# A graph layer's head by pairs of tiles, and its message bias moved behind the product

## What was changed

The LayerNorm, the transposes, the evacuation of `h` and conv1 go by four pairs of tiles instead of two halves, with four transpose banks. The message bias is no longer a product: ScalarE copies the product out without ReLU, VectorE adds the bias (loaded as 128 rows) in two operations behind the first conv2 sum, and ScalarE applies ReLU in place before the exponentials. On the load queues the first weights go ahead of the last pair of x, and the bias goes behind the adjacency. The tiles are shared between ScalarE and VectorE in a new way (ScalarE normalizes 1 and 5, before it had 2, 3 and 7), and there are fewer warm-up products.

```diff
-WARM_UP, WARM_STATS, WARM_VAR, WARM_RSTD = 13, 1, 1, 2
+WARM_UP, WARM_STATS, WARM_VAR, WARM_RSTD, WARM_H = 10, 1, 1, 1, 1
-        B_TRANS, B_CONV1, B_MSG, B_SE, B_WARM = (0, 1), (2, 3), (4, 5), 6, 7
+        B_TRANS, B_CONV1, B_MSG, B_SE, B_WARM = (0, 1, 6, 7), (2, 3), (4, 5), 6, 5
 # SyncE queue
-            for g in (0, 2):
-                at = slice(g * GROUP, (g + 1) * GROUP)
-                sp.dma_start(xt[:, at], x_tok[:, at]).then_inc(s_x[g], 16)
+            sp.dma_start(xt[:, pair_tiles(0)], x_tok[:, pair_tiles(0)]).then_inc(s_x[0], 16)
             sp.dma_start(first_sb[:], first).then_inc(s_first, 16)
+            sp.dma_start(xt[:, pair_tiles(3)], x_tok[:, pair_tiles(3)]).then_inc(s_x[3], 16)
             sp.dma_start(w2_raw[:], w2).then_inc(s_w2, 16)
...
             sp.dma_start(mask[:], mask_t).then_inc(s_mask, 16)
+            sp.dma_start(bias_m[:], bias_rows).then_inc(s_row, 16)
 # GpSimd
-            for k in range(2):
-                at = half_tiles(k)
-                pool.wait_ge(var_done, k + 1)
-                pool.tensor_tensor(rstd[:, at], var_eps[:, at], minus_half1[:, at], ALU.pow).then_inc(rstd_done, 1)
+            for p in range(3):
+                norm_power(p)
             pool.wait_ge(affine_chain, 1)
             pool.tensor_tensor(scale_c[:], tmp_c[:], minus_half[:, 0:2], ALU.pow).then_inc(scale_pow, 1)
+            norm_power(3)
 # ScalarE
-            for g in (1, 3):
+            for g in (1, 2):
...
-            act.wait_ge(brow_zero, 1)
-            act.dma_start(brow[0:2], bias_rows).then_inc(s_row, 16)
...
-                act.activation(msg[:, half_tiles(q)], message_lot(q), ACT.Relu).then_inc(ms_act, 1)
+                act.activation(msg[:, half_tiles(q)], message_lot(q), ACT.Copy).then_inc(ms_act, 1)
...
             act.activation(wg_hi[:, CON:AGG + 1], wg_raw[:, CON:AGG + 1], ACT.Copy).then_inc(wg_hi_done, 1)
+            for q in range(2):
+                act.wait_ge(mb_done, q + 1)
+                act.activation(msg[:, half_tiles(q)], msg[:, half_tiles(q)], ACT.Relu).then_inc(relu_done, 1)
             for b in range(CORE_B):
                 affinity(b)
 # VectorE
             norm_stats(0)
+            norm_moments(0)
             norm_stats(1)
-            norm_moments(0)
-            norm_stats(2)
-            norm_stats(3)
             norm_moments(1)
             dve.wait_ge(rstd_done, 1)
             norm_apply(0)
-            norm_apply(1)
-            dve.wait_ge(s_row, 16)
-            dve.tensor_copy(brow_hi[:], brow[:]).then_inc(brow_hi_done, 1)
-            dve.wait_ge(brow_hi_done, 1)
-            dve.tensor_scalar(brow_low_row[:], brow_hi[:].bitcast(f32), ident[:, 1:2], None, ALU.mult)\
-                .then_inc(brow_low_done, 1)
-            dve.wait_ge(brow_low_done, 1)
-            dve.tensor_tensor(brow_parts[:], brow[:], brow_low_row[:], ALU.subtract).then_inc(bias_set, 1)
+            norm_stats(2)
+            norm_moments(2)
+            dve.wait_ge(rstd_done, 2)
+            norm_apply(2)
+            norm_apply(3)
             dve.wait_ge(s_first, 16)
...
-            dve.wait_ge(rstd_done, 2)
-            for t in (4, 5, 6):
-                norm_apply(t)
+            norm_stats(3)
+            norm_moments(3)
+            dve.wait_ge(rstd_done, 3)
+            norm_apply(4)
             dve.wait_ge(scale_pow, 1)
...
+            dve.wait_ge(rstd_done, 4)
+            norm_apply(6)
+            norm_apply(7)
 
             h_hi_part(0)
+            dve.wait_ge(pad_set, 1)
+            dve.wait_ge(c1_act, 1)
+            dve.tensor_tensor(dif0[:], shifted(c1[:, 0], UC), twice(c1[:, 1, :, 0:UC]), ALU.subtract).then_inc(d0_done, 1)
             h_lo_part(0)
-            h_hi_part(1)
...
+            h_hi_part(1)
             h_lo_part(1)
...
+            dve.wait_ge(s_row, 16)
+            for q in range(2):
+                dve.wait_ge(ms_act, q + 1)
+                dve.tensor_tensor(msg[:, half_tiles(q)], msg[:, half_tiles(q)],
+                                  bias_m[:].unsqueeze(1).to_broadcast([P, HALF_TILES, P]), ALU.add).then_inc(mb_done, 1)
             dve.wait_ge(s_mask, 16)
 # TensorE
-            transpose_x(0, 2)
-            pe.wait_ge(ones_r_set, 1)
-            pe.wait_ge(bias_set, 1)
-            for q in range(2):
-                message_bias(q)
+            transpose_x(0, 1, 1)
+            warm(WARM_H)
             pe.wait_ge(s_first, 16)
             conv1(0)
-            transpose_x(1, 1)
-            for q in range(2):
-                messages(q, 0)
+            transpose_x(1, 3, 0)
+            messages(0, 0)
             conv1(1)
+            transpose_x(2, 4, 2)
+            messages(1, 0)
+            conv1(2)
+            transpose_x(3, 6, 0)
+            messages(0, 1)
+            conv1(3)
             space_points()
-            for q in range(2):
-                messages(q, 1)
+            messages(1, 1)
```

More of the change, by code:

```diff
@@ L61, in gnn_layer @@
         wse_sb, vcol = first_sb[:, 2 * P:2 * P + FEAT], first_sb[:, 2 * P + FEAT:FIRST]
-        brow, brow_hi, brow_low_row = sb("brow", [P, P]), sb("brow_hi", [P, P], f32r), sb("brow_low_row", [P, P])
-        brow_parts, ones_r = sb("brow_parts", [P, P], f32r), sb("ones_r", [P, P], f32r)
+        bias_m = sb("bias_m", [P, P])
         p_own, p_sum = sb("p_own", [P, QB]), sb("p_sum", [P, 2 * QB])
@@ L110, in gnn_layer @@
             sem(n) for n in ("s_first", "s_row", "s_w2", "s_wg", "s_mask", "s_res"))
-        pool_chain, ident_set, half_set, ones_set, ones_r_set, pad_set = (
-            sem(n) for n in ("pool_chain", "ident_set", "half_set", "ones_set", "ones_r_set", "pad_set"))
+        pool_chain, ident_set, half_set, ones_set, pad_set = (
+            sem(n) for n in ("pool_chain", "ident_set", "half_set", "ones_set", "pad_set"))
         rows_done, minus_rows_done, twice_rows_done, base_f_done = (
@@ L139, in gnn_layer @@
                              "cand_done"))
-        rh_done, brow_zero, brow_hi_done, brow_low_done, bias_set, e_done, nk_done, y_done = (
-            sem(n) for n in ("rh_done", "brow_zero", "brow_hi_done", "brow_low_done", "bias_set", "e_done", "nk_done",
-                             "y_done"))
+        rh_done, mb_done, relu_done, e_done, nk_done, y_done = (
+            sem(n) for n in ("rh_done", "mb_done", "relu_done", "e_done", "nk_done", "y_done"))
         def halves(k):
@@ L148, in half_tiles, with pair_tiles, pair_tokens @@
             return slice(k * HALF_TILES, (k + 1) * HALF_TILES)
+        def pair_tiles(p):
+            return slice(GROUP * p, GROUP * (p + 1))
+        def pair_tokens(p):
+            return slice(GROUP * P * p, GROUP * P * (p + 1))
         def shifted(x, n):
@@ L211, in _, with norm_power @@
             pool.wait_ge(half_set, 1)
-            for k in range(2):
-                at = half_tiles(k)
-                pool.wait_ge(var_done, k + 1)
+            def norm_power(p):
+                at = pair_tiles(p)
+                pool.wait_ge(var_done, p + 1)
                 pool.tensor_tensor(rstd[:, at], var_eps[:, at], minus_half1[:, at], ALU.pow).then_inc(rstd_done, 1)
+            for p in range(3):
+                norm_power(p)
             pool.wait_ge(affine_chain, 1)
             pool.tensor_tensor(scale_c[:], tmp_c[:], minus_half[:, 0:2], ALU.pow).then_inc(scale_pow, 1)
+            norm_power(3)
             pool.wait_ge(s_first, 16)
@@ L227, in _ @@
         def _(act):
-            for g in (1, 3):
-                at = slice(g * GROUP, (g + 1) * GROUP)
-                act.dma_start(xt[:, at], x_tok[:, at]).then_inc(s_x[g], 16)
-            act.wait_ge(brow_zero, 1)
-            act.dma_start(brow[0:2], bias_rows).then_inc(s_row, 16)
+            for g in (1, 2):
+                act.dma_start(xt[:, pair_tiles(g)], x_tok[:, pair_tiles(g)]).then_inc(s_x[g], 16)
             def centre(t):
@@ L239, in scaled, with h_evac @@
                 act.activation(xt[:, t], xt[:, t], ACT.Copy, scale=rstd[:, t]).then_inc(xa_done, 1)
-            def h_evac(k):
-                act.wait_ge(tr_done, k + 1)
-                act.activation(h[:, halves(k)], bank[B_TRANS[k]][:], ACT.Relu).then_inc(h_done, 1)
+            def h_evac(p):
+                act.wait_ge(tr_done, p + 1)
+                act.activation(h[:, pair_tokens(p)], bank[B_TRANS[p]][:, 0:GROUP * P], ACT.Relu).then_inc(h_done, 1)
             def conv1_evac(k):
@@ L286, in _ @@
             act.wait_ge(mean_done, 1)
-            centre(2)
-            centre(3)
+            centre(1)
             act.wait_ge(rstd_done, 1)
[L290 to L293, removed]
+            scaled(1, 1)
             h_evac(0)
-            act.wait_ge(rstd_done, 2)
-            scaled(7, 3)
+            act.wait_ge(mean_done, 3)
+            centre(5)
             h_evac(1)
+            act.wait_ge(rstd_done, 3)
+            scaled(5, 2)
+            h_evac(2)
             act.wait_ge(affine_chain, 6)
@@ L300, in _ @@
             conv1_evac(0)
+            h_evac(3)
```

(45 more changed lines are left out.)

## What the kernel has to compute

```python
h = relu(layernorm(x))                       # x: 32 x 256 x 128
# gnn layer on h, weights 128 wide:
c = relu(bn1(conv1d(h, conv1_w)))            # kernel 1
c = bn2(conv1d(c, conv2_w, pad=8))           # kernel 17
x_conv = relu(c + h)
s = h @ w_se.T + b_se                        # 3 points
dist = sq[:, :, None] + sq[:, None, :] - 2 * s @ s.T     # sq = sum(s * s)
A = exp(-dist) * adj
msg = relu(h @ w_msg.T + b_msg)
x_nmp = A @ msg
gi = concat(x_conv, x_nmp) @ w_ih.T + b_ih
gh = h @ w_hh.T + b_hh
r, z = sigmoid(gi_r + gh_r), sigmoid(gi_z + gh_z)
n = tanh(gi_n + r * gh_n)
out = x + (1 - z) * n + z * h
```

## Where the time went without the edit

| what | before |
|---|---|
| time of the runs | 54.25 us (53.75 to 54.38) |
| the profiled execution's own time | 54.41 us |
| its span (slowest core, 6) | 52.4 us |
| spans of the eight cores | 51.6 to 52.4 us |
| granted TensorE clock, by core | 0.977 to 1.000 |
| TensorE matmul busy | 45.3 us (87%) |
| VectorE busy | 40.4 us (77%) |
| ScalarE busy | 25.0 us (48%) |
| GpSimd busy | 4.7 us (9%) |

### One profiled run, no edit

One profiled execution on the slowest core, in us unless ns is written; L12 is line 12 of the kernel. 1 busy time (PEld: TensorE's weight loads), 2 busy tenths in 40 slices (PEclk: granted clock), 3 DMA queues, 4 the chain that ended last, 5 costly groups with the idle time before them and its releaser, 6 DMA issues.

```text
span 52.4 us, 777 instructions; the slowest of 8 cores (51.6 to 52.4 us)
## 1 busy us (share of the span) xinstructions
PE 45.3 (87%) x273; PEld 38.7 (74%) x273; DVE 40.4 (77%) x98; ACT 25.0 (48%) x44; POOL 4.7 (9%) x14
## 2 busy tenths in 40 slices
PE   2999935899999999999999999999999999997000
PEld 2999913584698888899987999988876687896000
DVE  3238199999999999999940799999694959889820
ACT  0360623536899994899102930081308040875100
POOL 4300708820000000000000000000000000000000
PEclk9999999999999999999999999999999999999999
DMA  0496899963999000000000000000000000000441
GB/s 0 150 243 41 252 286 292 286 246 87 394 407 328 28 0 0 0 0 0 0 0 0 0 0 0 13 0 0 0 0 0 0 0 0 0 0 0 167 174 59
DMA packets 1735, 4.52 MB, mean 86 GB/s; under 512 B 194, under 2 KB 1092, under 8 KB 1476
## 3 DMA queue, kind: packets, MB, share of 16 engines
q1 hardware_dynamic: 1440, 4.22, 25.9%
q10 hardware_dynamic: 292, 0.26, 1.5%
HBM read 3.96 MB, written 0.52 MB: 86 GB/s over the span
## 4 chain that ended last, share of the span: by engine, by line
PE 59%; DVE 15%; DMA 10%; ACT 5%; issue 5%; SPq 1%; DVEq 0%
PE bank L592 28%; PE bank L597 18%; DMA xt<-x_tok 10%; PE bank L626 4%; PE bank L616 3%; DVE cand L411 3%; PE bank L653 2%; DVE stats L354 2%; DVE xc L534 1%; DVE base L527 1%; ACT cand L278 1%; DVE xc_lo L540 1%; DVE tr L400 1%; PE bank L619 1%; ACT xc_hi L256 1%
## 5 line engine op out<-in xcount | busy, mean ns | idle before, releaser
L602 PE MATMUL bank<-ones 128*128 128x128 f32 x34 | 5.9, 353 | 1.0 <-DVE ones L419 1.0
L602 PEld LDWEIGHTS bank<-ones 128*128 128x128 f32 x34 | 5.7, 263 | 1.1 <-DVE ones L419 1.0
L388 DVE TENSOR_TENSOR mask<-bank,mask 128x512 f32<-128x512 f32 x4 | 2.5, 683 | 2.4 <-ACT bank L252 2.4
L354 DVE BATCH_NORM_STATS2 stats<-xt 128x6 f32<-128x128 f32 x8 | 1.7, 281 | 3.0 <-DMA xt<-x_tok 3.0
L592 PE MATMUL bank<-xa_hi,wa_hi 128*128 128x256 f32 x14 | 4.0, 285 | 0.0
L256 ACT ACTIVATE xc_hi<-xc 128x512 fp32r<-128x512 f32 x2 | 1.3, 631 | 5.7 <-DVE xc L534 5.7
L592 PE MATMUL bank<-xa_lo,wa_hi 128*128 128x256 f32 x14 | 4.0, 285 | 0.0
L592 PE MATMUL bank<-xa_hi,wa_lo 128*128 128x256 f32 x14 | 4.0, 284 | 0.0
L597 PE MATMUL bank<-dif,w_sum 128*128 128x256 f32 x16 | 3.8, 379 | 0.0
L252 ACT ACTIVATE bank<-bank 128x512 f32<-128x512 f32 x4 | 2.1, 589 | 3.4 <-PE bank L653 3.4
L597 PE MATMUL bank<-mask,msg 128*128 128x256 f32 x16 | 3.6, 379 | 0.0
(11 more groups left out here) (127 smaller groups left out, 120.6 us busy)
## 6 DMA issues: line engine op xcount, KB each, us to landing
w_raw<-w SPq DMA_DIRECT2D x1, 1088.0 KB, 9.2
mask<-mask_t SPq DMA_DIRECT2D x1, 1024.0 KB, 4.8
wg_raw<-wg SPq DMA_DIRECT2D x1, 576.0 KB, 10.4
res<-x_chan SPq DMA_DIRECT2D x1, 512.0 KB, 6.1
xt<-x_tok SPq DMA_DIRECT2D x2, 128.0 KB, 4.0
xt<-x_tok ACTq DMA_DIRECT2D x2, 128.0 KB, 4.2
out<-final SPq DMA_DIRECT2D x1, 256.0 KB, 2.1
out<-final SPq DMA_DIRECT2D x2, 128.0 KB, 2.0
```

What stands on the lines that cost most here:

```text
L354: last = dve.bn_stats(stats[:, t], xt[:, t])
L388: dve.tensor_tensor(mask[:, b], bank[B_DIST[b]][:], mask[:, b], ALU.mult).then_inc(aff_done, 1)
L602: pe.matmul(bank[B_WARM][:, 0:P], ones[:], ones[:], start=True, stop=True)
```

## Forecast, written ahead of the run

The prediction took the head to be bound by a chain of small steps, not TensorE; 0.5 us from earlier exponentials and a vanished 0.44 us wait made about 0.9 us off 54.25 us: 53.4 us, range 52.5 to 54.4 us.

## Timing with the edit

The kernel now needs 1.1% more time.

The changed kernel takes 54.72 us (median of 20 runs) against 54.11 us for the kernel before (20 runs). The ratio is 1.0106, with a 95% interval from 1.0086 to 1.0125. So the change makes the kernel slower by 1.1%, about 0.6 us, and the forecast of 53.4 us was wrong in direction and in size. The medians hold every run; ratios, intervals and means of spans leave out the few slow executions, over 1.5% above the fastest of the same kernel.

A forecast was written before the change was run, and what follows sets the result against it.

The forecast's parts named there:

- 0.9 us from the head and the middle: Whole kernel: 0.5 us from earlier exponentials plus 0.44 us from a vanished VectorE wait, about 0.9 us off 54.25 us.
- the gain at the head: Head, before conv2: about 3.4 us plus 0.4 us freed, 2.1 us coming back, so TensorE some 1.7 us earlier.
- TensorE reaches conv2 1.7 us earlier, near 13.1 us: Start of conv2: bias off the path and six tiles through conv1 early bring TensorE there some 1.7 us earlier.
- VectorE should be about 0.7 us earlier: VectorE's stream: losing the bias preparation (about 0.8 us) should make it only about 0.7 us earlier.
- Two bias additions and a last ReLU set the start of the exponentials: Middle: additions (0.65 us each) and ReLU (0.6 us) start the exponentials at 28.0 us against 28.50 us, leaving 0.5 us.
- The wait of 0.44 us for the second aggregation goes: Second aggregation: VectorE's 0.44 us wait should vanish, as TensorE is ahead.
- The other side, x landing later behind the first weights, 54.8 us: Counter-case: late x, handovers eating the head's gain, exponentials 0.5 us later, giving 54.8 us; no separate chance given.

## Looking back

### Why the prediction was wrong

The main cause of the measured loss is the order of the loads. With the first weights (151.5 KB) issued between the first and the last pair of x on SyncE's queue, the first pair of x lands later on the slowest cores. Put alone into the kernel before, this order made it 1.2% slower (54.95 us). Taken alone out of the changed kernel, it brought that back to the time of before (54.16 us, ratio 1.0005). The latest of the eight cores then starts its statistics at 4.57 us instead of 5.27 us, and the time of the kernel is that of its slowest core.

Two parts of the prediction's sum failed. It had no term for the load order, which costs 0.6 us. And it expected 0.9 us from the head and the middle, where with the old load order the measured gain is nothing (54.16 us): the gain at the head was read from one untypical core, VectorE's stream became longer instead of shorter, and the ReLUs hold up the exponentials.

The first conv2 products on core 5 (start, duration), in the kernel before and in the changed one:

```profile
13.96 1.91 PE L597 MATMUL bank<-dif,w_sum 128*128 128x256 f32 x8
...
14.55 1.90 PE L606 MATMUL bank<-dif,w_sum 128*128 128x256 f32 x8
```

Point by point:

- **TensorE reaches conv2 1.7 us earlier, near 13.1 us.** This was wrong, and the failed step is the base of the subtraction. It was read from one core, whose third pair of x landed at 6.32 us, so that VectorE waited 1.26 us for it between the two halves: from the first statistics to those of the second half it took 2.82 us (6.34 - 3.52), on the seven other cores of the kernel before 1.47 to 1.73 us. Core 5 of the kernel before shows a continuous head, with conv2 9.76 us behind the first statistics (13.96 - 4.20); core 5 of the changed kernel has 9.28 us (14.55 - 5.27). The head by pairs is worth 0.5 us to TensorE, not 1.7 us. Two cores of the changed kernel, whose first pair landed at about 3.5 us, do start conv2 at 12.8 us, before the forecast 13.1 us; but they end first, and the slowest core sets the time. Taking the bias off the path did not free anything by itself either: with the bias moved to VectorE and the head still by halves, conv2 began 9.74 us after the first statistics (14.00 - 4.26), because VectorE then waited 0.51 us for GpSimd's power and 0.44 us for `h`.
- **VectorE should be about 0.7 us earlier.** This was wrong in sign. From the first statistics to the first conv2 sum (`p_sum`) VectorE needs 21.87 us on core 5 of the changed kernel (27.14 - 5.27) and 21.19 us on core 5 before (25.39 - 4.20). The bias preparation did go away, 0.79 us. But a pair of tiles takes 0.95 us of statistics and moments (6.22 - 5.27), while four tiles together took 1.47 us (5.67 - 4.20). Four times 0.95 is 0.86 us more than twice 1.47. One more tile to normalize on VectorE costs 0.26 us, and a wait of 0.30 us for conv1's first evacuation comes on top.
- **Two bias additions and a last ReLU set the start of the exponentials.** This was right as a term: from the end of `p_sum` to the first exponential I had 1.9 us, and the trace shows 1.77 us (27.88 to 29.65 us). Its base was wrong: VectorE was expected to be 0.7 us earlier there and is 0.7 us later. So the exponentials do not start 0.5 us earlier, but 0.76 us later, counted from the first statistics (24.38 us, 29.65 - 5.27, against 23.62 us, 27.82 - 4.20, on core 5 before). What I did not ask is whether the ReLUs have to stand there. TensorE's distances were done at 28.40 us (27.25 + 1.15). With the ReLUs behind the exponentials the changed kernel took 54.07 us, 0.65 us less, so this order costs as much as the load order does. It is not the loss against the kernel before by itself, since the changed kernel with its ReLUs in place and the old load order takes 54.16 us. It is what used up the gain of the head.
- **The wait of 0.44 us for the second aggregation goes.** This was right: VectorE runs into that step without idle time at 37.71 us. Counted from the first statistics, the new program is 0.75 us later at the mask (25.06 against 24.31 us) and only 0.09 us later at this step (32.44 us, 37.71 - 5.27, against 32.35 us, 37.02 - 4.67, on core 3 before). The vanished wait is the larger part of what came back, and the new program is as long as the old one after the first landing (47.5 against 47.4 us).
- **The other side, x landing later behind the first weights, 54.8 us.** This was the way it went, 0.1 us from the measured time, though not by the terms named there: the gain at the head did not vanish (0.5 us of it is there for TensorE), the exponentials come 0.76 us later and not 0.5, and the landing alone is 0.6 us. That the number came so close is in part luck, since no price stood beside the landing. I put the range's upper end at 54.4 us, below the case that I had named. The load order was in the diff and had no term in the sum. It deserved one, as every core waits for that landing and in the kernel before VectorE is idle for it for 2.4 to 2.9 us on the cores where it is late.

Why does the first pair land later when something behind it is exchanged? The traces show a part. On some cores the loads begin late, and only there does the exchange cost time. In the eight profiles, 21 of 64 cores had moved at most 33 thousand bytes by 2.5 us; their first statistics start at 4.01 to 4.67 us with the old load order (14 cores) and at 4.72 to 5.41 us with the new one (7 cores). The other cores start at 3.36 to 4.54 us with the old order and at 3.35 to 4.36 us with the new one. These are windows of core 5, such a late core, of the changed kernel (busy time of each engine, granted clock, DMA share, GB/s):

```profile
0.00:2.50 2.50, 1.46 (x7) 1.46 (x8) 0.47 (x4) 0.87 (x1) 1.08 (x9) 1.00 0.02 1
2.50:3.50 1.00, 1.00 (x6) 1.00 (x6) 0.00 (x0) 0.41 (x1) 0.00 (x0) 1.00 0.82 217
3.50:5.27 1.77, 1.76 (x11) 1.56 (x9) 0.00 (x0) 0.00 (x0) 0.00 (x0) 1.00 1.10 269
```

Core 3 of the kernel before, in the same view:

```profile
0.00:2.50 2.50, 1.46 (x7) 1.46 (x8) 0.74 (x6) 0.25 (x1) 1.08 (x9) 1.00 0.07 7
2.50:3.50 1.00, 1.00 (x6) 1.00 (x6) 0.00 (x0) 1.00 (x1) 0.00 (x0) 1.00 0.92 233
3.50:4.67 1.17, 1.17 (x10) 1.17 (x9) 0.00 (x1) 0.04 (x1) 0.00 (x0) 1.00 1.26 308
```

Both moved almost nothing in the first 2.5 us. By its first statistics core 5 had moved about 695 thousand bytes (1 x 2.5 + 217 + 269 x 1.77), and core 3 about 611 thousand (7 x 2.5 + 233 + 308 x 1.17). The awaited pair is 131 thousand bytes (128 KB), all of x is 524 thousand, and x with the first weights is 679 thousand. So on such a core the first pair is complete only when far more than itself has been moved. The Trainium skill says, on the page "DMA: Bandwidth & Descriptors", section "Two DMAs through the same engine are not ordered", that nothing orders DMAs across the 16 engines. The trace agrees: on core 5 the 16 updates of the first pair's semaphore arrive from 3.59 to 5.25 us, while the first update of the first weights' semaphore is already there at 4.28 us.

The number of bytes issued does not explain the delay, though. In both orders x and the first weights have been issued by 2.1 us, before a late core moves anything to speak of; only their places in the two queues differ. What in the exchange delays the pair was not separated: the size of the load next behind it (151.5 KB instead of 128 KB), its shape (rows of 1212 bytes instead of 1024), or the pairs of x that changed queues with it. The cause below the load order stays open.

### What to carry to other kernels

A load does not have to stand in front of another one to delay it. Here what was issued close behind the first awaited load changed its landing by 0.7 us on late cores, so it belongs to its price, and that price is read on the cores where the landing is late, which need not include the one in the profile's page. Before subtracting from a chain, read the same stretch on all cores, counted from the first landing: here one core's 1.26 us wait for data, absent on the other seven cores, helped to make a 0.5 us gain look like 1.7 us. And when work moves to an engine with idle time, ask whether its follow-up (here two ReLUs) stands in front of something that others wait for; behind it, the same work cost nothing that the times show (54.03 us against 54.14 us for the kernel before, with the old head and the old load order).

### What the runs showed of the hardware

- The start of the loads differs by core within one execution: by 2.5 us from the start of the span core 5 of the changed kernel had moved about 3 KB and core 0 about 180 KB (1 and 72 GB/s over 2.5 us). In the eight profiles 1 to 4 of the 8 cores had moved at most 33 thousand bytes by then, and 2 to 5 had their first statistics at 4.2 us or later.
- With the exchange of one 128 KB and one 151.5 KB load behind it, the start of the first statistics moved from at most 4.67 us to as late as 5.41 us, while the earliest cores stayed at 3.35 to 3.67 us in either order. Only cores whose loads start late are affected.
- The 16 semaphore updates of one 128 KB load do not arrive together: on core 5 of the changed kernel they are spread over 1.66 us (3.59 to 5.25 us), and the wait ends with the last.
- Counted from the first landing, the cores repeat each other closely: the mask starts 25.05 or 25.06 us after the first statistics on six of the eight cores of the changed kernel.
